# Norm, features and router of each tile moved into the last gather phase, and expert slot tables from float16 products

### What is the reference?

```python
h = x @ W_in + b_in
for l in range(3):
    agg = segment_sum(h[src], dst, num_segments=n) / deg
    h = relu(agg @ W_agg[l] + h @ W_self[l] + b_hid[l])
return h @ W_out + b_out
...
rh = relu(features @ router_w1 + router_b1)
expert_logits = softmax(rh @ router_w2 + router_b2)
top_w, top_i = top_k(expert_logits, 2)
routing_weights = softmax(top_w)
...   # three dense products per expert
combined = sum(sel * routing_weights)
...
x = x + gnn(layernorm(x), ...)
x = x + ffn(layernorm(x), ...)
```

### What does the change do?

Two things are changed. First, the work between the last gather phase and the softmax moves into that phase. In step i the tile that was finished in step i-1 still gets its residual and statistics (the copy of the statistics into a table of all tiles goes), and the tile before that gets its normalisation, its features, their transposes, the router's two products, and a store of the features, in slots between the 17 turns. The reciprocal square root, before one ScalarE call for all tiles and one VectorE reciprocal, is now an integer first guess and three Newton steps on VectorE, 128 x 1 values, for each tile, after the first turn's addition. The transposes, products and PSUM reads of the router go to banks 5 and 6; ScalarE has no part in it any more. Second, the one-hots and item numbers for the slot tables are float16 and not float32; item numbers travel as the 16-bit patterns of float16 values.

```diff
-        item_lo, item_hi = ([acc[:, (2 * w + r) * EROW * P:(2 * w + r) * EROW * P + EROW * width]
-                             .rearrange("p (b c) -> p b c", b=EROW) for r in range(2)]
+        item_lo, item_hi = ([acc[:, (2 * w + r) * EROW * P:(2 * w + r) * EROW * P + EROW * width // 2]
+                             .bitcast(F16).rearrange("p (b c) -> p b c", b=EROW) for r in range(2)]
...
+        item_h = room(ITEMS // 2).bitcast(F16)
+        item_code = room(ETILES // 2).bitcast(F16)
...
+            def store_features(f):
+                to = tile_of(f)
+                sp.wait_ge(feat_ready, f + 1)
+                sp.dma_start(f_tiles[:, bass.ds(to, 1), :], feat3).then_inc(f_stored, 16)
+
+            start_step(LAYERS - 1, 0, lambda: sp.wait_ge(tile_stored, 16 * ((LAYERS - 1) * NT + 1)),
+                       nothing)
+            start_step(LAYERS - 1, 1, lambda: load_tile(0), nothing)
+            with sp.Fori(2, STEPS) as i:
+                start_step(LAYERS - 1, i, lambda: load_tile(i - 1), lambda: store_features(i - 2))
             load_tile(STEPS - 1)
+            store_features(STEPS - 2)
+            store_features(STEPS - 1)
...
-            pool.iota(item_no, [[P, ITEMS]], base=1, channel_multiplier=1,
-                      allow_small_or_imprecise_dtypes=True).then_inc(e_consts, 1)
+            pool.iota(item_no.bitcast(I32), [[P, ITEMS]], base=CODE + 1, channel_multiplier=1)\
+                .then_inc(e_consts, 1)
...
+            pool.tensor_copy(item_h.bitcast(I16), item_no.bitcast(I32)).then_inc(e_consts, 1)
...
-                                       item_no[:, bass.ds((i * 2 + r) * EROW, EROW)].unsqueeze(2)
+                                       item_h[:, bass.ds((i * 2 + r) * EROW, EROW)].unsqueeze(2)
...
-            act.activation(rstd[:, :], mv3[:, :, 1], ACT.Sqrt, bias=eps_t[:, 0:1])\
-                .then_inc(std_ready, 1)
...
-            def router_hidden(i):
-
-                act.wait_ge(lg_done, CREDIT + i)
-                for h in range(2):
-                    act.wait_ge(rh_done, i * 2 + (h + 1))
-                    act.activation(rhT[:, h * FH:(h + 1) * FH], banks[5 + h][:, 0:FH], ACT.Relu,
-                                   bias=rb1).then_inc(rh_ready, 1)
-            features_in(0)
-            with act.Fori(0, BODIES - 1) as i:
-
-                router_hidden(i)
-                features_in(i + 1)
-            router_hidden(BODIES - 1)
             for k in range(2):
...
+            def turn_features(f, n):
+                pe.wait_ge(feat_ready, f + 1)
+                pe.wait_ge(self_evac, CREDIT + n)
+                for k in range(KC):
+                    ins = pe.transpose(banks[5][:, k * P:(k + 1) * P], feat[:, k * P:(k + 1) * P],
+                                       ident[:, :])
+                ins.then_inc(feat_turned, 1)
+
+            def router_products(f, n):
+                pe.wait_ge(feat_t_ready, CREDIT + f + 1)
+                pe.wait_ge(tile_h_ready, CREDIT + n)
+                for k in range(KC):
+                    ins = pe.matmul(banks[6][:, 0:P], rw1[:, k], feat_t[:, k * P:(k + 1) * P],
+                                    start=(k == 0), stop=(k == KC - 1))
+                ins.then_inc(hid_done, 1)
+
+            def logit_products(f, n):
+                pe.wait_ge(hid_ready, CREDIT + f + 1)
+                pe.matmul(banks[6][:, 0:EXPERTS], hid_t, rw2, start=True, stop=True)\
+                    .then_inc(lg_done, 1)
+
+            FRONT = {4: turn_features, 9: router_products, 13: logit_products}
+
+            def turns(l, i, r, last):
...
                     if b == 5 and not isinstance(i, int) or b == 5 and i > 0:
+                        if last and (not isinstance(i, int) or i > 1):
+                            pe.wait_ge(lg_evac, CREDIT + i - 2)
                         turn_tile(n - 1)
                     if b == RING // 2:
 
                         pe.wait_ge(selfT_ready, n + 1)
                         pe.wait_ge(self_evac, CREDIT + n)
+                        if last and (not isinstance(i, int) or i > 1):
+                            pe.wait_ge(feat_t_ready, CREDIT + i - 1)
...
+                    if last and b in FRONT and (not isinstance(i, int) or i > 1):
+                        FRONT[b](i - 2, n)
...
+            def layer(l, last):
                 for r in range(HS):
-                    turns(l, r, r)
+                    turns(l, r, r, last)
                 with pe.Fori(1, STEPS // HS) as j:
                     for r in range(HS):
-                        turns(l, j * HS + r, r)
-                turn_tile(l * STEPS + (STEPS - 1))
-                tile_products(l, l * STEPS + (STEPS - 1))
-
-
+                        turns(l, j * HS + r, r, last)
+                n = l * STEPS + (STEPS - 1)
+                if last:
+                    turn_features(STEPS - 2, n + 1)
+                    pe.wait_ge(lg_evac, CREDIT + STEPS - 2)
+                turn_tile(n)
+                if last:
+                    router_products(STEPS - 2, n + 1)
+                tile_products(l, n)
+                if last:
+                    logit_products(STEPS - 2, n + 1)
+                    pe.wait_ge(lg_evac, CREDIT + STEPS - 1)
+                    for b in FRONT:
+                        FRONT[b](STEPS - 1, n + 1)
...
-            turn_features(0, f_rings[0])
-            with pe.Fori(0, BODIES // 2) as j:
-                for r in range(2):
-                    router_products(j * 2 + r)
-                    turn_features(j * 2 + r + 1, f_rings[1 - r])
-                    logit_products(j * 2 + r)
-            router_products(BODIES - 1)
-            logit_products(BODIES - 1)
...
                 def tile_stats(f, n):
                     tile = tile_of(f)
                     dve.wait_ge(biased, f + 1)
-                    go(dve, stat_ready, f * 3 + CREDIT)
+                    go(dve, stat_ready, f * 12 + CREDIT)
                     nc.vector.bn_stats(row_stat, selfp[:, bass.ds(tile * C, C)]).then_inc(stat_ready, 1)
-                    go(dve, stat_ready, f * 3 + (CREDIT + 1))
+                    go(dve, stat_ready, f * 12 + (CREDIT + 1))
                     nc.vector.bn_aggr(row_mv, row_stat).then_inc(stat_ready, 1)
-                    go(dve, stat_ready, f * 3 + (CREDIT + 2))
-                    nc.vector.tensor_copy(mv[:, bass.ds(tile * 2, 2)], row_mv).then_inc(stat_ready, 1)
+
+                def tile_scale(f):
+                    at = [f * 12 + (CREDIT + 2)]
+
+                    def chained(ins):
+                        ins.then_inc(stat_ready, 1)
+                        at[0] = at[0] + 1
+                        go(dve, stat_ready, at[0])
+
+                    go(dve, stat_ready, at[0])
+                    chained(nc.vector.tensor_scalar(row_var, row_mv[:, 1:2], EPS, None, ALU.add))
+                    nc.vector.tensor_scalar(row_half, row_var, -0.5, None, ALU.mult)
+                    chained(nc.vector.tensor_scalar(row_rs.bitcast(I32), row_var.bitcast(I32), 1, None,
+                                                    ALU.arith_shift_right))
+                    chained(nc.vector.tensor_scalar(row_rs.bitcast(I32), row_rs.bitcast(I32), -1.0,
+                                                    float(0x5F3759DF), ALU.mult, ALU.add))
+                    for _ in range(3):
+                        chained(nc.vector.scalar_tensor_tensor(row_nm, row_rs, row_half, row_rs, ALU.mult,
+                                                               ALU.mult))
+                        chained(nc.vector.scalar_tensor_tensor(row_rs, row_nm, 1.5, row_rs, ALU.add,
+                                                               ALU.mult))
+
+                def tile_shift(f):
+                    nc.vector.scalar_tensor_tensor(row_nm, row_mv[:, 0:1], -1.0, row_rs, ALU.mult,
+                                                   ALU.mult).then_inc(stat_ready, 1)
+
+                def tile_features(f):
+                    tile = tile_of(f)
+                    dve.wait_ge(stat_ready, f * 12 + (CREDIT + 12))
+                    dve.wait_ge(f_stored, f * 16 + 16)
+                    nc.vector.tensor_scalar(feat, selfp[:, bass.ds(tile * C, C)], row_rs, row_nm,
+                                            ALU.mult, ALU.add).then_inc(feat_ready, 1)
+
+                def features_turned(f):
+                    dve.wait_ge(feat_turned, f + 1)
+                    nc.vector.tensor_copy(feat_t, banks[5][:, 0:C]).then_inc(feat_t_ready, 1)
+
+                def router_hidden(f):
+                    dve.wait_ge(hid_done, f + 1)
+                    nc.vector.tensor_scalar(hid_t, banks[6][:, 0:P], rb1, 0.0, ALU.add, ALU.max)\
+                        .then_inc(hid_ready, 1)
+
+                def router_logits(f):
+                    tile = tile_of(f)
+                    dve.wait_ge(lg_done, f + 1)
+                    nc.vector.tensor_tensor(logits[:, bass.ds(tile * EXPERTS, EXPERTS)],
```

(147 more changed lines are left out.)

18 lines of the change are left out of this document (removed).

### What does the profiler show before the change?

The page is one execution under the profiler, slowest core; times in us unless marked ns, Lnnn a source line. Parts: engine busy times, 40 slices in busy tenths (PEclk is TensorE's granted clock), DMA queues, the critical chain, the costliest instruction groups (busy, mean ns, idle before and its releaser), DMA issues.

```text
span 4059.2 us, 99294 instructions
## 1 busy us (share of the span) xinstructions
PE 3117.4 (77%) x12136; PEld 1923.2 (47%) x12137; DVE 2514.0 (62%) x6413; ACT 679.6 (17%) x1408; POOL 2785.8 (69%) x2944
## 2 busy tenths in 40 slices
PE   6699987777777877777777777677777777768993
PEld 3665544434444443444444444344444444448993
DVE  9259976555555555555555555566666556656666
ACT  0589960000000000000000000000000000023551
POOL 0777747777777776777777777677777777616672
PEclk9899988888888788888778788788888888878997
DMA  3110013333333333333333333333333333331226
GB/s 96 37 28 0 1 47 112 112 112 112 112 112 112 112 112 100 112 112 113 112 112 112 112 112 112 99 112 113 110 111 112 111 111 110 94 119 55 91 91 222
DMA packets 206122, 404.53 MB, mean 100 GB/s; under 512 B 59408, under 2 KB 123664, under 8 KB 205904
## 3 DMA queue, kind: packets, MB, share of 16 engines
q0 software_dynamic: 132832, 335.11, 28.9%
q1 hardware_dynamic: 66688, 60.89, 4.6%
q10 hardware_dynamic: 6384, 6.42, 0.5%
HBM read 355.91 MB, written 46.31 MB: 99 GB/s over the span
## 4 chain that ended last, share of the span: by engine, by line
DMA 34%; PE 26%; issue 13%; DVE 8%; ACTq 7%; POOL 5%; DVEq 4%; ACT 2%; SPq 1%; POOLq 0%
DMA gath<-g_rows,tables 32%; PE bank L1115 7%; PE bank L1028 6%; ACTq L841 5%; POOL gath L637 5%; PE bank L1234 5%; DVE acc L1596 2%; PE bank L1245 2%; DVEq L1586 2%; DVE selfp L1341 1%; PE bank L1004 1%; PE bank L1125 1%; DMA hT_all<-expert_rows 1%; PE bank L1088 1%; ACT gath L757 1%
## 5 line engine op out<-in xcount | busy, mean ns | idle before, releaser
L637 POOL DMA_INDIRECT gath<-g_rows,tables x2346 | 2223.4, 948 | 744.5 <-ACTq L844 557.3
L1115 PE MATMUL bank<-gath,onehot 128*128 x4998 | 1930.7, 498 | 727.2 <-SPq L498 381.5
L1115 PEld LDWEIGHTS bank<-gath,onehot 128*128 128x128 f32 x4998 | 953.0, 227 | 1597.6 <-issue 1564.2
L1596 DVE TENSOR_TENSOR acc<-acc,bank 128x257 f32 x2499 | 1050.4, 420 | 659.4 <-PE bank L1115 463.1
L1508 DVE TENSOR_TENSOR onehot<-bank,tables 128x1152 f32<-128x1152 f32 (+1 forms) x294 | 379.3, 1291 | 494.5 <-PE bank L1115 357.5
L831 ACT COPY misc<-hT_all 128x256 f32 x147 | 59.4, 404 | 2891.2 <-PE bank L1115 2153.2
L623 POOL DMA_INDIRECT records<-selfp x320 | 317.7, 993 | 197.9 <-issue 100.5
L1028 PE MATMUL bank<-selfp 128*128 128x512 f16 x1856 | 310.5, 328 | 1.2 <-ACT selfp L800 0.8
L1028 PEld LDWEIGHTS bank<-selfp 128*128 128x128 f16 x1856 | 176.3, 97 | 135.0 <-ACT selfp L800 13.3
L800 ACT ACTIVATE selfp<-selfp,tables 128x128 f16<-128x128 f16 x464 | 222.4, 479 | 1.5 <-PE bank L1028 1.5
L1234 PE MATMUL bank<-acc 128*128 128x128 f32 x1664 | 205.5, 277 | 0.1
(11 more groups left out here) (284 smaller groups left out, 1983.9 us busy)
## 6 DMA issues: line engine op xcount, KB each, us to landing
gath<-g_rows,tables POOLq DMA_INDIRECT x2346
g_rows<-wg SPq DMA_DIRECT2D x98, 128.0 KB
hT_all<-expert_rows SPq DMA_DIRECT2D x14, 896.0 KB, 11.6
acc<-in_x SPq DMA_DIRECT2D x7, 896.0 KB, 11.2
g_rows<-gath SPq DMA_DIRECT2D x7, 896.0 KB
wg<-in_x SPq DMA_DIRECT2D x49, 128.0 KB
features<-gath SPq DMA_DIRECT2D x7, 896.0 KB, 4.1
out_rows<-selfp ACTq DMA_DIRECT2D x7, 896.0 KB, 9.1
```

What stands on the lines that cost most here:

```text
L637: pool.indirect_dma_start(gath3[:, j % RING, 0:C], None, g_dram[l % 2], bass.IndirectOffsetOnAxis(ap=slot_src[:, j:j + 1], axis=0))\
L1115: pe.matmul(banks[bank_of(b)][:, 0:AW], onehot3[:, b], gath[:, bass.ds(place, AW)], start=True, stop=True).then_inc(summed, 1)
L1596: nc.vector.tensor_tensor(acc[:, row], acc[:, row], banks[bank_of(b)][:, 0:AW], ALU.add)\
```

### How long did it take before?

| what | value |
|---|---|
| time, median of 3 runs | 4064.69 us (4062.88 to 4066.77) |
| profiled execution, its own time | 4061.7 us |
| its span | 4059.2 us |
| busy: PE | 3117.4 us (77%) |
| busy: DVE | 2514.0 us (62%) |
| busy: POOL | 2785.8 us (69%) |
| busy: ACT | 679.6 us (17%) |
| DMA | 404.53 MB, mean 100 GB/s |

### What did the forecast say?

GpSimd's issue of gathers was taken to set the last gather phase's pace, with 2.5 us of VectorE slack a step. Savings of 59 us and 165 us added gave 4065 - 59 + 165 = 4171 us; predicted 4165 us, range 4060 to 4235 us.

### What happened to the run time?

Run time went up by 3.9%.

The changed kernel takes 4223.17 us (median; 4219.32 to 4224.07) against 4064.43 us before: a ratio of 1.0388, 95% interval 1.037 to 1.0406, some 159 us slower. The profiled execution took 4219.32 us with a span of 4217.3 us.

What follows compares the result with a forecast made beforehand.

Steps and rivals of the forecast that it cites:

- The main cause: Last gather phase: ten tiny VectorE operations in one lump behind each step's first addition, nine chained, about 3.5 us.
- The rival: Last gather phase, from the experiments: the router's transposes and products on TensorE are the cost; no chance given.
- A term that was too small: Last gather phase: a step grows by about 6 us less 2.5 us of slack, 3.5 us; 47 steps about 165 us.
- those 6 us: Work added to a gather step: lump 3.5 us, features, logits and evacuations 0.5 us, TensorE's work about 1.7 us.
- A term that was too large: Slot tables: with one-pass products GpSimd's 2.08 us multiply bounds a 3.3 us round; 14 rounds save about 16 us.
- A term that held: Stage between last gather phase and softmax: 55 us go, some 12 us come back for the last two tiles.

### Why was the prediction right in its direction, and where its terms were off?

**The main cause, which the prediction named.** The kernel got slower because the reciprocal square root, ten operations on 128 x 1 values of which nine wait one for the other, stands as one chain on VectorE in nearly every step of the last gather phase, once for each of the 49 tiles. VectorE is the engine that empties TensorE's banks there, and TensorE may be only four turns ahead of it. In the trace the chain moves the second addition of a step from 0.64 us to 3.67 us behind the first. The step grew from 20.08 us to 24.40 us, 207.2 us over 48 steps. With the root left out the kernel took 4082.37 us, 141 us less than the changed kernel; with the same ten operations spread behind the first nine additions of a step (and the features used a step later) it took 4061.24 us, as fast as before (ratio 0.9997, interval 0.9987 to 1.0006). What is slow is the unbroken chain, not its work: the ten operations are some 0.15 to 0.3 us long in the trace, and with one of them between two additions these stood 0.63 us apart, against 0.64 us without one.

The Trainium skill, on the page "Perfetto Trace Analysis", section "Optimizing Scalar/DVE Operations", says that a VectorE operation carries a fixed access cost of about 60 ns on SBUF, that the profiled latency is about twice that, and that half of it overlaps with the next instruction. The trace agrees in kind: a 128 x 1 operation shows 0.15 us, and the one operation of the root that takes nothing from its neighbour starts 0.08 us behind it. The dependent ones, each of which waits for a semaphore of the one before, start 0.29 to 0.44 us apart.

**The rival falls.** That the router's transposes and products on TensorE would be the cost: without them, and without VectorE's reads of their banks, the kernel still took 4180.05 us, and the step 23.65 us. Nothing on TensorE waits for the features in that run, and its waits for VectorE were still 310.0 us over 48 steps, against 309.3 us in the changed kernel. So the wait for the features is in the main where the chain's delay lands, and not a second cause of its size.

**A term that was too small: 3.5 us for a step, measured 4.32 us.** The prediction added about 6 us of work to a step and took off 2.5 us, because VectorE waits that long for products in each step. The chain could not use those waits: with the root left out the step gave back 2.79 us of the chain's 3.0 us. Over 48 steps the waits were 109.7 us before and grew to 134.5 us; in the timeline they come behind TensorE's late start in a step, and a chain in front of that start moves them along. TensorE's waits for VectorE grew from 169.5 us to 309.3 us. For small pieces the waits were slack in part: with the ten operations spread they fell to 58.9 us. Another place for the whole chain helped little: with it in the middle of the step, and the features used a step later, the kernel took 4180.34 us and the step 23.55 us, and TensorE waited for VectorE at another product.

The other parts of those 6 us were off as well, and in part it is luck that the sum came so near. As they were listed (3.5 us for the chain less 0.4 us for a copy that goes, 0.5 us for VectorE's features, logits and evacuations, 1.7 us for TensorE's added products) they add up to 5.3 us, and 5.3 - 2.5 = 2.8 us would have been the forecast for a step. VectorE's features, logits and evacuations are 64.2 us busy over 48 steps, 1.34 us in a step and not 0.5 us. TensorE's added products are 82.2 us busy, 1.7 us in a step as forecast, but most of that was not paid: without the router's part the step was 0.75 us shorter, at a clock that was lower too (0.75 granted, and 0.79 with the router).

**A term that was too large: 16 us from the slot tables, measured 3.8 us.** The prediction took GpSimd's multiply, 2.08 us in a round, as all that is left. It is not, because the multiply and one of the round's two VectorE one-hots, that of 128 x 728, run one behind the other: 2.08 us and then 0.96 us in which GpSimd waits, 3.03 us a round, against 3.3 us before. This one-hot starts while GpSimd still multiplies for the round before and then takes up to 2117 ns, 0.78 us of it behind the multiply's end; the other, of 128 x 896, starts ahead of the multiply and keeps its 1.08 us. The float32 kernel had this too (its longest one-hot took 2117 ns), but there many of these one-hots waited for the products first and met only the end of a multiply or none: those of 128 x 728 took 1235 ns on average before and take 2024 ns now. With the multiply moved to VectorE no one-hot took over 1084 ns, and the stage fell from 44.7 us to 39.3 us. The products did shrink as intended, from 38.9 us to 11.0 us of busy time; they were not what ended the round.

The Trainium skill, on the page "SBUF — State Buffer", section "Who interferes with whom", says that the two engines contend only for a shared pair of ports, that this is an exclusive lock, and that a VectorE instruction with two SBUF inputs contends with a GpSimd instruction that reads SBUF. The trace agrees: the 128 x 728 one-hot, with two SBUF inputs, takes up to 2117 ns when it starts while the multiply runs, and 917 ns or less where there is no multiply on GpSimd.

**A term that held.** The stage between the phase and the softmax: 55 us less 12 us for the last two tiles was forecast, a gain of 43 us; it is 47.3 us. So the sum was +165 - 43 - 16 = +106 us, and the trace has +207.2 - 47.3 - 3.8 = +156 us.

**What stays open.** With the chain spread, a step is still 0.96 us longer than before, and without the root 1.53 us. Which of the features, the three reads of the router's banks and TensorE's 1.4 us of added busy time in a step (66.9 us / 48) makes up that rest was not taken apart. How long GpSimd's multiply takes by itself is open too: in the kernel before and in the changed one each multiply starts 0.26 to 0.28 us behind the start of a 128 x 896 one-hot and runs beside it.

### What carries over to other kernels?

Work that is moved into a loop has to be priced by how long it holds up the engine that the others wait for, and so by its dependent chain, not by its busy time: a chain of ten tiny operations cost 3 us in line, and with the same ten each put behind a large independent operation the kernel was as fast as before the change. A wait that stands in the loop already is slack only if the added work can run in it; if it is the answer to a late start, a lump that delays the start moves the wait along, and small pieces behind the start can fill it. Before making one engine of a round faster, see whether the instructions of the other two run side by side or hold each other up.

### What did the runs show of the hardware that was not expected?

VectorE and GpSimd hold each other up in the table stage: a 128 x 728 one-hot, 0.90 us where no multiply runs on GpSimd, takes 2.11 us when it starts under GpSimd's 2.08 us multiply, and ends 0.78 us behind it. A 128 x 896 one-hot that starts 0.28 us ahead of the multiply keeps its 1.08 us. Moved to VectorE, the same multiply took 0.90 us, so one engine alone did the round's three operations in 2.66 us (3795.11 us to 3797.77 us), faster than the two did together in 3.03 us. On GpSimd, beside such a one-hot, the multiply gained nothing from float16: 2079 ns with float32 operands and 2075 ns with float16. Part of these 2.08 us may be a wait for the one-hot; no run has the multiply on GpSimd without one beside it.
